# A recommender tower on one core: layer 1's s tiles read from shifted rows, with x rows held three times in DRAM

**Profile.** The page is one execution under the profiler, slowest core; times in us unless marked ns, Lnnn a source line. Parts: engine busy times, 40 slices in busy tenths (PEclk is TensorE's granted clock), DMA queues, the critical chain, the costliest instruction groups (busy, mean ns, idle before and its releaser), DMA issues.

```text
span 1526.1 us, 15804 instructions
## 1 busy us (share of the span) xinstructions
PE 1451.1 (95%) x4724; PEld 818.1 (54%) x4724; DVE 1418.1 (93%) x1027; ACT 551.7 (36%) x462; POOL 990.7 (65%) x624
## 2 busy tenths in 40 slices
PE   5477998999999999999999999999999999999999
PEld 3134554555555555555555555555555555555557
DVE  7276997999999999999999999999999999999972
ACT  2032333343333434343333334343333333343346
POOL 7788888885998888888859988888888500000000
PEclk9698999999999999999999999999999999999999
DMA  4877869786778787777887688777888777675500
GB/s 110 184 174 180 194 137 222 178 194 181 185 194 204 191 207 176 181 194 177 199 193 203 180 198 189 177 196 181 193 194 206 191 193 199 157 190 127 140 1 1
DMA packets 112684, 265.97 MB, mean 174 GB/s; under 512 B 21357, under 2 KB 47421, under 8 KB 112513
## 3 DMA queue, kind: packets, MB, share of 16 engines
q1 hardware_dynamic: 92382, 260.14, 66.6%
q0 software_dynamic: 19840, 5.30, 5.0%
q10 hardware_dynamic: 432, 0.16, 0.0%
HBM read 190.19 MB, written 8.21 MB: 130 GB/s over the span
## 4 chain that ended last, share of the span: by engine, by line
PE 87%; DMA 5%; DVE 3%; SPq 2%; issue 1%; ACT 1%; DVEq 0%; ACTq 0%
PE ps L613 55%; PE ps L623 27%; PE ps L601 2%; DVE unit_ring L1014 2%; DMA s_tiles<-x_rows 1%; DMA x_tiles<-x_rows 1%; DMA t_tiles<-in_hot_tables 1%; DMA t_tiles<-hidden 1%; DVE low_ring L1056 1%; PE ps L734 1%; PE ps L735 1%; PE ps L736 1%; SPq L450 1%; PE ps_x L558 1%; SPq L448 0%
## 5 line engine op out<-in xcount | busy, mean ns | idle before, releaser
L535 POOL DMA_INDIRECT emb<-in_tbl,ids_ring x605 | 981.5, 1622 | 184.5 <-issue 184.5
L613 PE MATMUL ps<-unit_ring,w_sb 128*128 128x512 f32 (+1 forms) x2048 | 933.4, 598 | 41.9 <-DVE unit_ring L1014 39.8
L1014 DVE TENSOR_TENSOR unit_ring<-s_tiles,t_tiles 128x1024 f32<-128x1024 f32 (+1 forms) x512 | 739.4, 1486 | 20.0 <-DMA s_tiles<-x_rows 11.4
L613 PEld LDWEIGHTS ps<-unit_ring,w_sb 128*128 128x128 f32 (+1 forms) x2048 | 387.5, 191 | 460.6 <-issue 391.7
L859 ACT ACTIVATE high_ring<-unit_ring 128x1536 fp32r<-128x1536 f32 (+1 forms) x256 | 323.9, 1271 | 540.5 <-DVE unit_ring L1014 504.3
L1056 DVE TENSOR_TENSOR low_ring<-unit_ring,high_ring 128x1536 fp32r<-128x1536 f32 (+1 forms) x256 | 380.4, 1486 | 1.9 <-ACT high_ring L859 1.9
L623 PE MATMUL ps<-high_ring,w_high 128*128 128x512 f32 x640 | 354.3, 554 | 1.9 <-DVE low_ring L1056 1.9
L623 PE MATMUL ps<-low_ring,w_high 128*128 128x512 f32 x640 | 252.2, 394 | 0.0
L623 PE MATMUL ps<-high_ring,w_low 128*128 128x512 f32 x640 | 249.5, 390 | 0.0
L1014 DVE TENSOR_TENSOR unit_ring<-x_tiles 124x1536 f32<-124x1536 f32 x124 | 209.5, 1753 | 22.4 <-DMA x_tiles<-x_rows 22.4
L623 PEld LDWEIGHTS ps<-high_ring,w_high 128*128 128x128 f32 x640 | 120.6, 188 | 80.2 <-issue 56.4
(11 more groups left out here) (75 smaller groups left out, 301.7 us busy)
## 6 DMA issues: line engine op xcount, KB each, us to landing
s_tiles<-x_rows SPq DMA_DIRECT2D x160, 512.0 KB, 9.2
x_tiles<-x_rows SPq DMA_DIRECT2D x155, 468.0 KB
t_tiles<-hidden SPq DMA_DIRECT2D x128, 512.0 KB, 13.2
left_tiles<-x_rows SPq DMA_DIRECT2D x124, 128.0 KB, 3.1
emb<-in_tbl,ids_ring POOLq DMA_INDIRECT x605
x_rows<-x_stage SPq DMA_DIRECT2D x15, 256.0 KB
x_rows<-x_stage SPq DMA_DIRECT2D x15, 192.0 KB
x_tiles<-x_rows SPq DMA_DIRECT2D x93, 28.0 KB
```

The costliest lines, as they stand in the source:

```text
L535: nc.gpsimd.indirect_dma_start(out=emb[i % EMBS][:, f * D:(f + 1) * D], out_offset=None, in_=tables[f], in_offset=bass.IndirectOffsetOnAxi ...
L613: mm = nc.tensor.matmul(acc[:, q * BANK:(q + 1) * BANK], weights[0:rows, order.index(pair), :], unit_ring[0:rows, slot, n * len(banks) + a ...
L1014: nc.vector.tensor_tensor(out[:, 0:len(unit) * len(banks), :], operand(left, [a for a, _ in unit]), operand(right, [b for _, b in unit]), ...
```

**Old kernel.**

| | us |
|---|---|
| median of 3 runs (1527.14 to 1530.05) | 1527.5 |
| the profiled execution's own time | 1528.24 |
| its span in the trace | 1526.1 |
| TensorE matmul busy | 1451.1 (95%) |
| VectorE busy | 1418.1 (93%) |
| ScalarE busy | 551.7 (36%) |
| GpSimd busy | 990.7 (65%) |
| DMA issue to landing, s tiles (512 KB each, 160 of them), median | 9.2 |
| DMA issue to landing, t tiles (512 KB each, 128 of them), median | 13.2 |

**Reference program.**

```python
e = jnp.stack([tbl_0[ids[:, 0]], ..., tbl_38[ids[:, 38]]], axis=1)   # (2048, 39, 16)

def _cin_layer(h, h0, W, b):
    z = jnp.einsum('bhd,bmd->bhmd', h, h0)
    z = z.reshape(z.shape[0], -1, z.shape[-1])
    y = jnp.einsum('oc,bcd->bod', W, z) + b[None, :, None]
    return jax.nn.relu(y)
y0 = _cin_layer(h0, h0, W0, b0)                      # h0 = e; 128 outputs
next_hidden, direct0 = y0[:, :64, :], y0[:, 64:, :]
direct1 = _cin_layer(next_hidden, h0, W1, b1)        # 64 x 39 pairs, 128 outputs
z = jnp.sum(jnp.concatenate([direct0, direct1], axis=1), axis=-1)
h = jnp.concatenate([z, dense_ctx], axis=1)
h = jnp.maximum(h @ W_top1 + b_top1, 0.0)
h = jnp.maximum(h @ W_top2 + b_top2, 0.0)
y = h @ W_top3
```

**Modification.** Layer 1's pairs are assigned to partitions anew: in s tile k, partition 8u + v holds field (5(u + v) + k) mod 39 instead of 5v + k, so each group of 8 partitions begins five rows after the one before. The weights are laid out to match, on the host; pairs that come twice get a zero weight the second time. The s loads keep their shape and size and read rows 0 to 114 of DRAM. For that the x rows lie there nearly three times (1840 lines of 512 bytes instead of 1008): six writes from `x_stage` per tile instead of three. For tile 0 the missing rows are copied from DRAM to DRAM, after its first x load has been issued, and the queue waits for the copies before it goes on.

```diff
-X_WRITES = 3
+X_WRITES, FIRST_WRITES = 6, 3
+SROWS = RX * (UY + VX - 2) + RX
+LATE = SROWS - 2 * F
-        x_dram = nc.dram_tensor("x_rows", [TILES, XD + AGAIN * P, P], F32, kind="Internal").ap()
+        x_dram = nc.dram_tensor("x_rows", [TILES, SROWS * D, P], F32, kind="Internal").ap()
             return bass.AP(rows.tensor, rows.offset + k * (D * P) + h * COLS,
-                           [[0, UY], [RX * D * P, VX], [1, COLS]])
+                           [[RX * D * P, UY], [RX * D * P, VX], [1, COLS]])
-                whole, again = to(0, PIECES - 1), to(XD, AGAIN)
-                last = to((PIECES - 1) * P, 1, LAST_PIECE)
+                end = (PIECES - 1) * P
+                whole = [to(copy * XD, PIECES - 1) for copy in range(3)]
+                last = [to(copy * XD + end, 1, lines) for copy, lines in enumerate((LAST_PIECE, LAST_PIECE, LATE * D - end))]
                 sp.wait_ge(x_staged, i + 1)
-                sp.dma_start(whole, x_stage[:, 0:PIECES - 1, :]).then_inc(x_written, 16)
-                sp.dma_start(last, x_stage[0:LAST_PIECE, PIECES - 1:PIECES, :]).then_inc(x_written, 16)
-                sp.dma_start(again, x_stage[:, 0:AGAIN, :]).then_inc(x_written, 16)
+                sp.dma_start(whole[0], x_stage[:, 0:PIECES - 1, :]).then_inc(x_written, 16)
+                sp.dma_start(last[0], x_stage[0:LAST_PIECE, PIECES - 1:PIECES, :]).then_inc(x_written, 16)
+                sp.dma_start(whole[1], x_stage[:, 0:PIECES - 1, :]).then_inc(x_written, 16)
+                sp.dma_start(last[1], x_stage[0:LAST_PIECE, PIECES - 1:PIECES, :]).then_inc(x_written, 16)
+                sp.dma_start(whole[2], x_stage[:, 0:PIECES - 1, :]).then_inc(x_written, 16)
+                sp.dma_start(last[2], x_stage[0:LATE * D - end, PIECES - 1:PIECES, :]).then_inc(x_written, 16)
+            def copy_first_s():
+                lines = x_dram[0]
+                rest, end = (2 * F - XROWS) * D, (PIECES - 1) * P
+                sp.dma_start(lines[XROWS * D:2 * XD, :], lines[XD - rest:XD, :]).then_inc(x_written, 16)
+                sp.dma_start(lines[2 * XD:2 * XD + end, :], lines[0:end, :]).then_inc(x_written, 16)
+                sp.dma_start(lines[2 * XD + end:SROWS * D, :], lines[end:LATE * D, :]).then_inc(x_written, 16)
+                sp.wait_ge(x_written, 16 * X_WRITES)
             def load_x(i, h, last_use=None):
-                written = i * (16 * X_WRITES) + 16 * X_WRITES
+                first = isinstance(i, int) and i == 0
+                written = 16 * FIRST_WRITES if first else i * (16 * X_WRITES) + 16 * X_WRITES
             write_first_x()
             load_x(0, 0)
+            copy_first_s()
             load_second_x()
             load_s(0, 0)
     pairs = PLAIN1 + SPLIT1
     place = np.full((P, len(pairs)), -1)
+    seen = set()
     for p in range(P):
         u, v = divmod(p, VX)
         for n, (k, j) in enumerate(pairs):
-            if RX * v + k < F:
-                place[p, n] = (RY * u + j) * F + RX * v + k
+            pair = (RY * u + j) * F + (RX * (u + v) + k) % F
+            if pair not in seen:
+                place[p, n] = pair
+            seen.add(pair)
```

More of the change, by code:

```diff
@@ L112 @@
 RY, RX, UY, VX = 4, 5, 16, 8
+SROWS = RX * (UY + VX - 2) + RX
+LATE = SROWS - 2 * F
+assert XROWS <= F + (PIECES - 1) * P // D and 0 < LATE < F and LATE * D > (PIECES - 1) * P
 UNITS0 = [[LEFT], [(0, 3), (1, 3), (2, 3)], [(0, 4), (1, 4), (2, 4)]]
@@ L1245, in layer1_rows @@
         for n, (k, j) in enumerate(pairs):
-            if RX * v + k < F:
-                place[p, n] = (RY * u + j) * F + RX * v + k
+            pair = (RY * u + j) * F + (RX * (u + v) + k) % F
+            if pair not in seen:
+                place[p, n] = pair
+            seen.add(pair)
+    assert len(seen) == H1 * F
     return place
```

**Effect.** Run time stayed within half a per cent, up by 0.36%.

The changed kernel takes 1533.9 us (median, 1531.0 to 1534.77) against 1527.4 us of the kernel before in the same comparison: a ratio of 1.0036, 95% interval 1.0026 to 1.0046. By the medians it is 6.5 us slower; by the ratio, which isn't the quotient of the medians, 5.5 us (4.0 to 7.0). The forecast was 1538 us, with 1529 to 1547 as its range.

What follows compares the result with a forecast made beforehand. The prediction took VectorE to bound the kernel from the third tile on, and a chain through DMA the start; 6 + 2.5 + 2.5 = 11 us of added cost gave 1538 us, range 1529 to 1547.

Steps and rivals of the forecast that it cites:

- The spread reads gain nothing: s loads: reading spread rows instead of 16 times the same row was counted as 0 us gain.
- The way to the other side: s loads a third faster, shortening waits at 77 and 221 us by some 7 us each: 1524 us; faster had 0.13.
- Nothing is lost in the long part bound by VectorE: From the third tile on, extra writes and any speed of the s loads should cost nothing.
- The DRAM copies of tile 0 make layer 1 start 6 us later: Start, second x load's queue: waiting for three DRAM copies brings the t tile that opens layer 1 6 us later.
- a hole of 4 us: Start, after the copies: DMA engines run empty about 4 us until the next load is issued and on its way.
- Each of tiles 1 and 2 pays 2.5 us for the writes: Tiles 1 and 2: six writes instead of three, 416 KB more ahead of the x loads, about 2.5 us each.
- the forecast's 11 us: Whole kernel: 6 us for tile 0's copies plus 2.5 us of writes for each of tiles 1 and 2.

**Why the forecast had the direction right and the size too large.**

**Main cause.** The loss of 6.5 us lies in what the changed kernel writes ahead of loads that are waited for. The six writes per tile alone made the kernel 4.5 us slower (ratio 1.0029, 1.0012 to 1.0046), the DRAM copies of tile 0 with their wait alone 2.2 us by the medians (1.0024, 1.0008 to 1.0039). With the same rows written, but behind the x loads and with the copies on another queue, the kernel took 1528.67 us against 1527.89 (1.0009, 0.9995 to 1.0024).

**"The spread reads gain nothing": right.** The forecast took it from the DMA share and the GB/s in stretches where s tiles or x tiles moved. With the costs kept and the old eight rows read 16 times, the kernel took 1533.71 us, as with spread rows (1533.9); the hardware queue's 105678 packets took 1050 us of the 16 engines with repeated reads and 1046 with spread ones; and with the spread kept and its costs moved away the kernel was no faster than before (1.0009). The way to the other side (s loads a third faster) did not happen.

**"Nothing is lost in the long part bound by VectorE": right but for 1 us.** VectorE is busy 179.88 of 180 us there in both kernels. From tile 2's left tile to one of the last, though, it is 1027.4 us before (277.24 to 1304.64) and 1028.3 us after (282.35 to 1310.66). All four kernels with six or nine writes ahead of the loads have 1028.0 to 1028.4 us there, all four with three ahead 1027.4: 0.05 to 0.08 us for each of 12 tiles. In one tile, read closely, it comes in where VectorE needs a result of ScalarE's, which there took up TensorE's result 0.85 us later against VectorE; why, stays open.

**"The DRAM copies of tile 0 make layer 1 start 6 us later": the step that failed.** The forecast added the 2.2 us that the copies take to a hole of 4 us, as if the DMA engines' idle time were lost for good. The hole was there (a share of 0.48 from 61 to 67 us, 1.01 before), but layer 1 started at 93.1 us against 92.3. Over the three kernels with the copies and the three without them that are alike up to there the means are 94.1 and 93.5 us, with a scatter of some 3 us among those that are alike. With the hole alone, made by a wait for the first x load, it started at 92.33 us, and the whole kernel took 1.5 us more (1.0000 to 1.0029). Two things paid the hole back: VectorE had its first x tiles 15.4 to 16.9 us after the first issue in the four kernels whose queue waited before the second x load, and 17.1 to 19.6 us in the four others; and at 85 to 92 us the engines moved 244 to 279 GB/s in the first four, 213 to 232 in the others. The copies with the hole measured 2.2 us by the medians (1.2 to 6.0 by the ratio) where the term had 6.

**"Each of tiles 1 and 2 pays 2.5 us for the writes": right in kind; the sum is nearly right in part by luck.** From the first write's issue to the first load's it is 3.29 us with three writes, 5.32 with six and 6.91 with nine. After layer 1's start, VectorE's operation on the left tile of tile 1 came at 36.1 to 36.5 us in the three kernels that keep the old three writes, 38.1 to 38.2 in the three with six ahead of the loads and 40.0 with nine. In the means, six writes cost 1.8 us up to there, 1.8 more up to the next wait on s tiles, and 0.8 in the long part, where the forecast had nothing: 4.4 us in the traces, 4.5 (1.8 to 7.0) measured, 5 in the sum. Nine cost 6.2, less than twice that.

With the medians' 2.2 for 6 and 4.5 for 5 the forecast's 11 us become 6.7, near the measured 6.5. The intervals leave open by some 2 us how the loss divides between the copies and the writes.

**What to carry to other kernels.**

When a change adds writes that a later load must wait for, price the time from the first write's issue to the load's issue in the stages that still wait for DMA, and ask whether the loads right behind need them: here the same rows, written behind the x loads and copied on another queue, cost nothing measurable. A pause in a DMA queue isn't a loss of its own length, since here the load ahead of it was ready sooner with nothing queued behind it; take the landing that is waited for, not the engines' idle time. And before rearranging data so that reads don't repeat rows, compare what the repeated reads now cost per byte with other loads of the same trace.

**What the runs showed of the hardware.**

DMA reads of 4 KB that hit the same eight x rows in DRAM 16 times cost the engines as much, to about 1%, as reads that start five rows further each time: 1050 against 1046 us of 16 engines for all 105678 packets of the queue, 1053 against 1041 in a second pair of kernels with 105582. And what is queued behind a load on the same queue can delay it: VectorE had the first tiles of the first x load 15.4 us after its first issue when the second load waited for the first, and 18.1 us when the second was queued right behind; over all kernels it is 15.4 to 16.9 us with such a wait and 17.1 to 19.6 without.
